# Splitting each 1024-column running maximum into two of 512 columns in a graph kernel

### What does this kernel compute?

```python
# layer 1 (per graph; W_pre acts on [x_i, x_j])
h_mod = einsum('bnme,ed->bnmd', concat(h_i, h_j), W_pre) + b_pre
mean = einsum('bnm,bnmd->bnd', adj, h_mod) / deg
var  = relu(einsum('bnm,bnmd->bnd', adj, h_mod * h_mod) / deg - mean * mean)
mx, mn = max / min of h_mod over the neighbours (adj > 0)
m = concat([mean, mx, mn, sqrt(var + EPS)])
m_all = concat([m, m * log_deg / AVG, m * AVG / log_deg])
x = layernorm(x + concat([x, m_all]) @ W_post + b_post)
# layer 2
m = relu(relu(x @ W1 + b1) @ W2 + b2)
msg = relu(einsum('bij,bjh->bih', adj, m))
gi = msg @ W_ih.T + b_ih ; gh = x @ W_hh.T + b_hh
r, z = sigmoid(i_r + h_r), sigmoid(i_z + h_z)
n = tanh(i_n + r * h_n)
x = layernorm(x + (1 - z) * n + z * x)
```

### What was edited?

Each fold of 1024 columns is issued as two of 512, each half counted by a semaphore of its own (`folded_half`, `folded`) and waiting only for the same half of the fold before it. The bias product of the second layer and of the gates becomes one product over both halves, issued first and ahead of the wait for its other operand; the message products run through all halves of one part before the next part. In the last pair the two roots are taken by ScalarE (Sqrt) and VectorE (reciprocal) instead of a power on GpSimd. All step tables have new numbers; TensorE's first step in the first pair was W_TURN, a transposition by the identity matrix, and is now V, the value products.

```diff
 POOL_STEPS = {
-    ("W_TURN", 0, 0): (-614.65, -714.01, -618.58), ("V", 0, 0): (-536.77, -605.36, -538.33),
+    ("W_TURN", 0, 0): (-584.54, -549.41, -566.47),
+    ("V", 0, 0): (-562.29, -677.64, -565.58), ...
...
-LATE = ("AMP", ..., "YO", "OUT")
+LATE = ("AMP", ..., "YO", "OUT", "ROOTH", "ROOTO")
...
 def m2_product(q, c, past):
-    pe.wait_ge(emptied, through(later(past, pool_step(q, "M1"))))
+    empty(past)
...
+    o = pool_ps[:, c:c + H * P].rearrange("p (h n) -> p h n", h=H)
+    pe.matmul(o, ones_p[:], b_parts[:, 4 * D:6 * D].unsqueeze(1).to_broadcast([P, H, 2 * D]), start=True, stop=False)
+    pe.wait_ge(emptied, through(pool_step(q, "M1")))
     for nh in range(H):
-        pe.matmul(o, m1_t[:, nh * P:(nh + 1) * P], w2_s[:], start=True, stop=False)
-        i = pe.matmul(o, ones_p[:], b_parts[:, 4 * D:6 * D], start=False, stop=True)
+        i = pe.matmul(o[:, nh, :], m1_t[:, nh * P:(nh + 1) * P], w2_s[:], start=False, stop=(nh == H - 1))
...
 def message(q, c, past):
-    pe.wait_ge(m2_rest, q(2, 2))
-    for half in range(H):
-        for n, part in enumerate(parts):
+    for n, part in enumerate(parts):
+        if n:
+            pe.wait_ge(m2_rest, q(2, n))
+        for half in range(H):
...
 def gates(q, c, past, t0):
-    pe.wait_ge(emptied, through(later(past, pool_step(q, "MSG"))))
+    empty(past)
+    o = pool_ps[:, c:c + 2 * 4 * D].rearrange("p (b n) -> p b n", b=2)
+    pe.matmul(o, ones_p[:], b_parts[:, 0:4 * D].unsqueeze(1).to_broadcast([P, 2, 4 * D]), start=True, stop=False)
+    pe.wait_ge(emptied, through(pool_step(q, "MSG")))
...
 def h_squares(q):
+    if q.j == NPAIR - 1:
+        act.activation(blank[:, 1:2], blank[:, 0:1], ACT.Sqrt)
     act.wait_ge(y_h_s, q(1, 1))
     act.activation(squares_h[:], y_h[:], ACT.Square, scale=D ** -0.5).then_inc(squares_h_s, 1)
+    if q.j == NPAIR - 1:
+        act.wait_ge(var_h_s, q(1, 1))
+        act.activation(stats_h[:, 1, :], stats_h[:, 0, :], ACT.Sqrt, bias=eps_col[:]).then_inc(root_h_s, 1)
...          (o_squares in the same way)
 def fold(q, b, i):
-    if i == 1:
-        dve.wait_ge(taken, q(2, b + 1))
-    elif some(n := q(2 * (SLOTS - 1), b * (SLOTS - 1) + i - 1)):
-        dve.wait_ge(folded, n)
+    before = q(2 * (SLOTS - 1), b * (SLOTS - 1) + i - 1)
     dve.wait_ge(selected, burst_of(s) + 1)
-    dve.tensor_tensor(ext[b][:], main_ps[:, c:c + 2 * BANK], ext[b][:], ALU.max).then_inc(folded, 1)
+    for k, done in enumerate((folded_half, folded)):
+        if i == 1:
+            dve.wait_ge(taken, q(2, b + 1))
+        elif some(before):
+            dve.wait_ge(done, before)
+        half = ext[b][:, k * BANK:(k + 1) * BANK]
+        dve.tensor_tensor(half, main_ps[:, c + k * BANK:c + (k + 1) * BANK], half, ALU.max).then_inc(done, 1)
...
+def last_root(q, root_s, root, inverse):
+    dve.wait_ge(root_s, q(2, 1))
+    dve.reciprocal(inverse, root).then_inc(root_s, 1)
```

More of the change, by code:

```diff
@@ L70 @@
 POOL_STEPS = {
[18 rows of a table removed]
+    ("W_GRU", 0, 0): (-596.86, -494.76, -487.87), ("W_TURN", 0, 0): (-584.54, -549.41, -566.47),
[16 rows of a table added]
 }
 SELECT_STEPS = {
[L91 to L94, removed]
@@ L95 @@
-    ("SELECT", 0, 8): (-490.57, -488.04, -477.09), ("SELECT", 0, 9): (-484.73, -486.49, -473.72),
-    ("SELECT", 0, 10): (-480.42, -483.20, -469.48), ("SELECT", 0, 11): (-476.73, -478.67, -466.13),
-    ("SELECT", 0, 12): (-473.79, -473.74, -429.07),
+    ("SELECT", 0, 0): (-538.18, -582.13, -534.61), ("SELECT", 0, 1): (-535.08, -578.32, -531.84),
+    ("SELECT", 0, 2): (-534.11, -569.53, -530.33), ("SELECT", 0, 3): (-530.97, -556.93, -524.16),
+    ("SELECT", 0, 4): (-529.98, -548.76, -520.32), ("SELECT", 0, 5): (-526.73, -544.82, -513.13),
@@ L98 @@
+    ("SELECT", 0, 6): (-520.65, -531.79, -510.48), ("SELECT", 0, 7): (-518.36, -522.57, -505.50),
+    ("SELECT", 0, 8): (-516.38, -521.57, -500.58), ("SELECT", 0, 9): (-510.98, -517.03, -497.07),
+    ("SELECT", 0, 10): (-507.78, -510.94, -485.75), ("SELECT", 0, 11): (-506.29, -510.03, -480.56),
+    ("SELECT", 0, 12): (-501.55, -502.18, -475.28),
 }
 ACT_STEPS = {
-    ("FIRST", 0, 0): (-511.79, -545.22, -506.01), ("STD", 0, 0): (-503.48, -532.38, -516.62),
-    ("STD", 1, 0): (-494.81, -485.64, -471.97), ("FIRST", 1, 0): (-493.97, -499.88, -480.52),
@@ L102 @@
-    ("LOG", 0, 0): (-484.04, -487.90, -470.08), ("SQH", 0, 0): (-460.39, -459.41, -390.60),
-    ("NEW", 0, 0): (-419.07, -425.73, -255.61), ("SQO", 0, 0): (-347.25, -368.12, -86.01),
+    ("FIRST", 0, 0): (-538.72, -584.09, -535.78), ("STD", 0, 0): (-534.12, -547.42, -544.42),
+    ("STD", 1, 0): (-521.85, -536.82, -489.57), ("FIRST", 1, 0): (-521.50, -529.08, -508.39),
+    ("LOG", 0, 0): (-512.12, -508.28, -498.54), ("SQH", 0, 0): (-489.79, -484.66, -448.65),
+    ("NEW", 0, 0): (-446.10, -446.97, -129.17), ("SQO", 0, 0): (-374.17, -393.16, -120.09),
@@ L104 @@
 }
 VECTOR_STEPS = {
[L106 to L126, removed]
+    ("CENTRE_W", 0, 0): (-648.30, -552.68, -439.66), ("TABLE", 0, 1): (-567.21, -682.12, -565.43),
+    ("TABLE", 0, 2): (-554.08, -651.85, -555.73), ("TABLE", 0, 3): (-552.52, -619.52, -554.36),
@@ new lines @@
+    ("TABLE", 0, 4): (-550.58, -618.90, -552.13), ("TABLE", 1, 1): (-549.01, -618.00, -540.86),
+    ("TABLE", 1, 2): (-541.69, -614.95, -538.25), ("FOLD", 0, 1): (-537.39, -593.40, -534.01),
+    ("FOLD", 0, 2): (-536.16, -593.10, -533.21), ("TABLE", 1, 3): (-535.26, -606.78, -537.97),
+    ("FOLD", 0, 3): (-535.02, -584.23, -532.57), ("FOLD", 0, 4): (-534.71, -578.00, -529.98),
+    ("TABLE", 1, 4): (-534.52, -585.66, -536.80), ("FOLD", 0, 5): (-534.35, -573.50, -526.47),
+    ("FOLD", 0, 6): (-534.02, -568.66, -525.05), ("FOLD", 0, 7): (-533.11, -565.55, -520.56),
@@ new lines @@
+    ("FOLD", 0, 8): (-531.99, -561.87, -518.43), ("FOLD", 0, 9): (-531.22, -560.61, -516.55),
+    ("FOLD", 0, 10): (-530.59, -556.30, -515.36), ("FOLD", 0, 11): (-530.37, -556.21, -515.30),
+    ("FOLD", 0, 12): (-525.43, -548.60, -511.62), ("EXT", 0, 0): (-523.40, -542.96, -509.63),
+    ("FOLD", 1, 1): (-521.81, -541.24, -508.95), ("FOLD", 1, 2): (-520.69, -539.22, -507.96),
+    ("EXT", 0, 1): (-517.86, -540.51, -507.31), ("FOLD", 1, 3): (-516.36, -530.75, -503.37),
+    ("FOLD", 1, 4): (-511.56, -523.54, -498.03), ("FOLD", 1, 5): (-509.95, -518.88, -496.90),
@@ new lines @@
+    ("FOLD", 1, 6): (-509.75, -518.28, -495.35), ("FOLD", 1, 7): (-509.48, -513.16, -493.90),
+    ("FOLD", 1, 8): (-507.94, -510.41, -490.28), ("FOLD", 1, 9): (-507.81, -510.04, -487.69),
+    ("FOLD", 1, 10): (-507.65, -510.03, -486.16), ("FOLD", 1, 11): (-506.20, -508.18, -481.62),
+    ("FOLD", 1, 12): (-502.34, -503.12, -481.45), ("EXT", 1, 0): (-500.90, -501.33, -480.04),
+    ("EXT", 1, 1): (-499.73, -500.22, -479.27), ("VARH", 0, 0): (-489.14, -486.32, -451.60),
+    ("JOIN", 0, 0): (-458.39, -608.24, -510.81), ("CENTRE", 0, 0): (-403.56, -413.09, -273.60),
@@ L127 @@
+    ("CENTRE", 0, 1): (-393.97, -399.18, -245.95), ("VARO", 0, 0): (-373.54, -393.52, -245.15),
 }
 GPSIMD_STEPS = {
[L129 to L132, removed]
@@ L133 @@
-    ("AMP", 0, 0): (-466.06, -467.39, -440.70), ("ATT", 0, 0): (-465.78, -464.27, -428.87),
[4 rows of a table removed]
-    ("MINUS", 0, 0): (-412.99, -418.72, -341.82), ("PLUS", 0, 0): (-410.02, -424.62, -292.61),
-    ("ZPART", 0, 0): (-389.50, -407.89, -284.18), ("YO", 0, 0): (-388.98, -392.20, -270.38),
-    ("ROOTO", 0, 0): (-329.35, -357.20, -210.26), ("OUT", 0, 0): (-326.77, -330.76, -143.86),
+    ("BIAS", 0, 0): (-616.24, -667.69, -693.44), ("NARROW", 0, 0): (-591.27, -709.10, -589.70),
+    ("NARROW", 1, 0): (-587.19, -592.46, -584.18), ("STAT", 0, 0): (-534.73, -584.98, -545.29),
@@ new lines @@
+    ("STAT", 0, 1): (-531.97, -557.44, -535.36), ("STAT", 1, 0): (-525.39, -521.62, -510.50),
+    ("STAT", 1, 1): (-522.36, -499.08, -507.92), ("RATT", 0, 0): (-511.50, -492.79, -482.54),
+    ("ATT", 0, 0): (-490.60, -490.43, -466.17), ("AMP", 0, 0): (-488.77, -492.57, -467.95),
[4 rows of a table added]
+    ("MINUS", 0, 0): (-434.28, -434.95, -360.10), ("PLUS", 0, 0): (-433.79, -436.85, -313.12),
+    ("ZPART", 0, 0): (-416.78, -431.06, -330.42), ("YO", 0, 0): (-415.60, -421.88, -295.01),
+    ("ROOTO", 0, 0): (-365.09, -391.55, -228.60), ("OUT", 0, 0): (-354.93, -356.22, -212.40),
@@ L141 @@
 }
 SYNC_STEPS = {
-    ("LOAD_ADJ", 0, 0): (-446.93, -501.22, -414.12), ("LOAD_ADJ", 1, 0): (-425.06, -437.25, -411.62),
-    ("LOAD_X", 0, 0): (-406.10, -520.14, -379.86), ("LOAD_X", 1, 0): (-378.16, -440.19, -370.73),
-    ("STORE", 0, 0): (-137.71, -145.80, -137.11),
+    ("LOAD_ADJ", 0, 0): (-484.30, -578.52, -478.09), ("LOAD_ADJ", 1, 0): (-479.74, -494.33, -454.75),
+    ("LOAD_X", 0, 0): (-454.76, -564.05, -452.31), ("LOAD_X", 1, 0): (-442.33, -460.60, -359.57),
+    ("STORE", 0, 0): (-194.94, -232.40, -99.17),
@@ L177, in in_order @@
     return [(n, Pair(j)) for n, j in sorted(pairs, key=lambda p: place(*p))]
```

(34 more changed lines are left out.)

### What did one profiled run look like?

How to read it: one execution, slowest core, us unless ns; L and a number is a source line. 1 busy time by engine, 2 the same in 40 slices (tenths; PEclk the granted TensorE clock), 3 DMA queues, 4 the chain that set the end, 5 groups by cost and what they waited for, 6 DMA issues and landing times.

```text
span 650.5 us, 16435 instructions
## 1 busy us (share of the span) xinstructions
PE 598.6 (92%) x5733; PEld 410.2 (63%) x5733; DVE 588.4 (90%) x696; ACT 478.4 (74%) x979; POOL 376.8 (58%) x671
## 2 busy tenths in 40 slices
PE   7888999999999999999999999999999999998892
PEld 4565667666666666676666666666666666675541
DVE  4899999999999999999999999999999999999943
ACT  3666676778787878878787877878787786885721
POOL 3714547555565765657575565758566565757351
PEclk7999999999999999999999999999999999999997
DMA  3200101000010101001010100101010100000000
GB/s 101 75 22 3 37 6 38 6 22 22 3 38 13 39 6 30 21 3 46 5 47 5 30 22 17 30 6 47 5 30 7 36 18 6 15 2 10 1 17 17
DMA packets 22844, 14.64 MB, mean 23 GB/s; under 512 B 12266, under 2 KB 22636, under 8 KB 22764
## 3 DMA queue, kind: packets, MB, share of 16 engines
q1 hardware_dynamic: 22602, 13.56, 7.5%
q10 hardware_dynamic: 162, 0.03, 0.0%
HBM read 11.49 MB, written 2.10 MB: 21 GB/s over the span
## 4 chain that ended last, share of the span: by engine, by line
PE 70%; ACT 11%; issue 8%; DVE 8%; DMA 1%; POOL 0%; SPq 0%; POOLq 0%; ACTq 0%; DVEq 0%
PE main_ps L669 28%; DVE ext L1059 7%; PE pool_ps L660 7%; PE pool_ps L648 6%; PE pool_ps L770 5%; PE pool_ps L619 4%; PE pool_ps L707 3%; PE pool_ps L709 3%; PE pool_ps L708 3%; ACT onehot L894 2%; ACT L965 2%; PE pool_ps L753 1%; PE pool_ps L638 1%; PE pool_ps L636 1%; PE pool_ps L728 1%
## 5 line engine op out<-in xcount | busy, mean ns | idle before, releaser
L1059 DVE TENSOR_TENSOR ext<-main_ps,ext 128x1024 f32<-128x1024 f32 x384 | 469.5, 1223 | 33.9 <-PE main_ps L669 16.1
L669 PE MATMUL main_ps<-onehot,tab_t 32*128 32x256 f32 x3328 | 243.8, 403 | 13.7 <-DVE ext L1059 5.7
L669 PEld LDWEIGHTS main_ps<-onehot,tab_t 32*128 32x128 f32 x3328 | 149.7, 184 | 74.0 <-DVE ext L1059 47.8
L894 ACT ACTIVATE onehot<-pool_ps,mbias 128x512 f32<-128x512 f32 (+1 forms) x224 | 145.7, 654 | 35.5 <-PE pool_ps L660 34.1
L660 PE MATMUL pool_ps<-adjt_all,match 128*128 128x256 bf16 x448 | 87.8, 278 | 11.3 <-ACT u_p L910 5.8
L845 ACT ACTIVATE tab_t<-pool_ps 128x512 f32<-128x512 f32 (+1 forms) x128 | 65.8, 514 | 28.5 <-PE pool_ps L648 27.4
L648 PE MATMUL pool_ps<-ident,table 128*128 128x128 f32 x416 | 71.1, 285 | 7.7 <-ACT ms_t L845 5.1
L1071 DVE TENSOR_TENSOR table<-table,c_val 128x104 f32<-128x104 f32 (+3 forms) x128 | 71.7, 561 | 5.2 <-ACT c_val L845 4.9
L660 PEld LDWEIGHTS pool_ps<-adjt_all,match 128*128 128x128 bf16 x448 | 32.9, 97 | 60.3 <-ACT onehot L894 25.5
L648 PEld LDWEIGHTS pool_ps<-ident,table 128*128 128x128 f32 x416 | 46.5, 141 | 29.4 <-ACT onehot L894 15.4
L492 POOL TENSOR_TENSOR r_h<-n_parts,rz 128x256 f32<-128x256 f32 x15 | 11.2, 748 | 72.6 <-ACT n_parts L944 72.6
(11 more groups left out here) (153 smaller groups left out, 957.6 us busy)
## 6 DMA issues: line engine op xcount, KB each, us to landing
adj_f<-in_adj_tr SPq DMA_DIRECT2D x32, 256.0 KB, 2.8
x_t<-in_x_tr SPq DMA_DIRECT2D x32, 64.0 KB, 2.5
out<-y_out SPq DMA_DIRECT2D x32, 64.0 KB, 1.9
match<-in_match SPq DMA_DIRECT2D x1, 448.0 KB, 3.6
w_ext<-in_w_post SPq DMA_DIRECT2D x2, 48.0 KB
w_ms<-in_w_post SPq DMA_DIRECT2D x2, 48.0 KB
ident<-in_ident SPq DMA_DIRECT2D x1, 64.0 KB, 3.3
w_s<-in_w SPq DMA_DIRECT2D x4, 16.0 KB, 2.0
```

The costliest lines, as they stand in the source:

```text
L669: return pe.matmul(main_ps[:, at:at + N], tab_t[b][rows, i * P:(i + 1) * P], onehot[i // 2][rows, t * N:(t + 1) * N], start=True, stop=True)
L894: act.activation(onehot[d][:, 0:n], pool_ps[:, c:c + n], ACT.Relu, bias=mbias[:]).then_inc(emptied, 1)
L1059: dve.tensor_tensor(ext[b][:], main_ps[:, c:c + 2 * BANK], ext[b][:], ALU.max).then_inc(folded, 1)
```

### How long did it take before?

| what | value |
|---|---|
| time, median of 3 | 651.09 us (651.06 to 651.24) |
| profiled execution, own time | 652.27 us |
| its span | 650.5 us |
| TensorE (PE) busy | 598.6 us, 92% |
| VectorE (DVE) busy | 588.4 us, 90% |
| ScalarE (ACT) busy | 478.4 us, 74% |
| GpSimd (POOL) busy | 376.8 us, 58% |
| chain that ended last | PE 70%, ACT 11%, issue 8%, DVE 8% |
| folds on VectorE, line 1059 | 384 of 1223 ns, 469.5 us; 33.9 us idle before them |

### What did the forecast say?

TensorE and VectorE, both nearly full, were taken to bound the steady part. From 651.1 us, 0.7 (start), 0.9 (last root) and 0.2 (gates) gave 649.3, less a little for maxima in runs: 648.9 us, range 642 to 654.5.

### What happened to the run time?

The kernel now needs 0.9% more time.

The changed kernel takes 658.01 us (median of 6 runs, 655.07 to 658.44) against 651.28 us before in the same series: 1.009 times as long (95% interval 1.0069 to 1.0111). The profiled execution took 657.9 us, with a span of 656.1 us, against 652.27 and 650.5; that of the kernel before is itself about 1 us above its median.

The account below looks back on a forecast made before the run.

Parts of the forecast that it names:

- the term for the start: At the kernel's start, TensorE's first step no longer waits for the identity, landing at 6.88 us; worth about 0.7 us.
- The split on VectorE: Folds on VectorE: two halves hold it 1.20 us, against 1.14 or about 1.28 us for a whole; net near zero.
- the gain and loss: VectorE's folds: 0.08 us gained where maxima follow each other, 0.06 us lost where they stand alone, about equally frequent.
- maxima that come in runs: VectorE's maxima directly following each other; a little off the sum for them, from 649.3 to 648.9 us.
- The end: Kernel's end: 0.9 us saved at the root before the scaling and 0.2 us at the gate biases.
- the last root: Last variance's end to scaling's start: 1.59 us becomes about 0.65 with ScalarE root and VectorE reciprocal; 0.9 us saved.
- the gates: At the kernel's end, gate biases issued ahead of their wait save 0.2 us.
- the first root: Near the end, an earlier first root gains nothing, because idle products hold TensorE until 629.96 us.
- The rival: Isolated maxima prevail on VectorE, adding 23 us mostly absorbed by idle time; about 655 us; slower by over 0.2%: 0.23.
- a fraction of a per cent: Steady pairs: the new order of steps can move the period either way by this much.

### Why was the prediction wrong?

I forecast 648.9 us, faster, and 658.0 was measured, slower by 0.9%. The main cause is not the split of the maxima but the new step tables: with the tables of before and everything else changed, the kernel took 651.0 us, 7.0 less. Where the tables cost it, the traces show: in the first pair. The first graph's maximum was done at 39.35 us in both kernels, the second's 6.3 us later than before, and at the end of the span 5.6 us were lost. Which entries of the tables do it was not isolated.

- **The failed step: the term for the start, "the value products come first, worth about 0.7 us".** The value products did start 1.75 us earlier (5.32 instead of 7.07). But I had read one entry of a table in which every entry was new. The steps behind it were worse: TensorE now asked early for an adjacency that GpSimd narrows only behind the bias rows, whose transfer comes late, and waited 3.31 us; then ScalarE's and VectorE's work left it 1.28 and 1.61 us idle. By 39 us nothing was left of the early start, and by 62 us 6.3 us were lost.
- **What I did not have in the sum: the clock.** Behind the idle stretch TensorE was granted half its clock for 10.2 us. Two traces of the new order show its price, one of the changed kernel with whole maxima of 1024 columns put back, one with GpSimd's bias rows made later: from 24 us on TensorE did nearly the same in both, until at 37.4 us only the second fell to half the clock. From the first graph's maximum to the second's it took 22.8 us with the fall and 18.7 without it; the kernel before took 16.6. So by these single traces some 4.1 of the 6.3 us are the clock, and some 2 are the new order at the full clock. Which idle time tips the clock stays open: of those two traces only one fell, and when VectorE's centring of the weights was moved out of the way the clock still fell at the same place, for 3.4 us, and the kernel took 656.35 us. The Trainium skill, "TensorE: Matmul & The Clock Gate", Part 1, says that the clock is set by how busy TensorE has been recently, at one of two levels, 1.2 and 2.4 GHz. The granted clock of 0.50 behind 0.47 us of work between 36 and 39 us agrees.
- **The split on VectorE: the cost right, the sign of the small rest wrong.** I put a half at 0.60 us and the gain and loss near zero, and took 0.4 us off the sum for maxima that come in runs. Four halves took 2.40 us. (A whole maximum that the next one waits for is 1.29 us by the row of five that I read, not 1.28.) The split alone made the kernel 1.4 us slower (652.84 against 651.4), 0.1 us a pair, and taking it out of the changed kernel left 658.45. VectorE's busy time grew by 13.0 us with the split alone (588.4 to 601.4), but most of that was idle time before: the idle time ahead of the maxima fell from 33.9 to 21.9 us. That a small loss is left has a likely reason, which was not tested: two halves take 1.28 us from first start to last end where a whole one takes 1.22, so a slot is given back later; TensorE's waits on folds between 80 and 600 us grew from 0.5 to 2.8 us in total with the split alone.
- **The end: right, and a little more.** I put 1.1 us on it, 0.9 for the last root and 0.2 for the gates. The last root went from 1.59 to 0.65 us as estimated; the gates, from the end of the message's copy to the start of the second sigmoid, from 3.04 to 2.81; the first root gained nothing, since the state was ready 1.8 us before the idle products let TensorE go on. From the last graph's maximum to the end it is 1.5 us less. Just ahead of that, the last graph had lost another 0.5 us against before, in a stretch with 3.4 us at the lower clock.
- **The rival: wrong one.** I named isolated maxima as the strongest way to slower and gave it about 655 us. The time came near that for another reason. What I should have named is that an order of steps, replaced as a whole, can starve the filling of the pipeline. I put the new order at "a fraction of a per cent" in the period, where it was right, and gave the start no price. (Over 14 pairs the changed kernel lost 0.27 us. The split alone lost 1.4 there, and the new order with whole maxima 1.3, so the parts do not add up.)

### What carries over to other kernels?

When a change brings a new order of steps, read the start and the end of each engine's queue entry by entry and ask of each early step what it waits for: this kernel fixes the order of every engine's steps, so the bias rows, whose transfer came late, held up the adjacency behind them in GpSimd's queue, and with it TensorE for 3.3 us. A stretch of a pipeline in which TensorE is half idle can cost twice, once as idle time and once as a lower granted clock in the stretch behind it (here some 2 and 4.1 us). To judge a bundle, put back the largest part whole: giving only the first pair the order of before gave 671.85 us and told little, all tables put back gave 651.0 us and the answer.

### What did the runs show of the hardware?

Two things I had not expected. First, nearly equal work of TensorE from 24 to 38 us did not fix its clock: it was busy for 0.33 us between 36 and 38 us in both traces compared above, and the granted clock behind it was 1.00 in one and 0.50 in the other. Such a kernel scatters: the one with whole maxima put back took 654.6 and 656.1 us at a mean granted clock of 0.985 and 0.986, and 658.4 to 660.1 us in four runs at 0.978, where the kernel before stayed within 651.2 and 653.6 on the same chip. (The link is not perfect: one run of the changed kernel took 656.0 us at 0.979, another 657.9 at 0.980.)

Second, two small instructions of VectorE grew beside GpSimd. In the changed kernel, VectorE's timeline, centring the weights:

```profile
34.43 1.23 DVE L1161 SCALAR_TENSOR_TENSOR w_ext<-w_mean,w_ext 128x192 f32<-128x192 f32 x1
35.58 1.19 DVE L1161 SCALAR_TENSOR_TENSOR w_ms<-w_mean,w_ms 128x192 f32<-128x192 f32 x1
```

while GpSimd, by its timeline, narrowed two adjacencies:

```profile
34.40 2.15 POOL L1307 TENSOR_TENSOR adjt_all<-adj_f,zero 128x512 bf16<-128x512 f32 x2
```

and in the kernel before, where GpSimd's last narrowing had ended at 34.98 us:

```profile
36.67 0.36 DVE L1133 SCALAR_TENSOR_TENSOR w_ext<-w_mean,w_ext 128x192 f32<-128x192 f32 x1
```

1.23 instead of 0.36 us, and 0.36 again when the centring was moved to 42.6 us, where GpSimd stood idle. The three instructions of this kind end 2.81 us after the first one's start, 0.89 before; the 1.9 us more lie just ahead of the last fold of the first graph, for which TensorE waited 1.61 us. The Trainium skill, "SBUF — State Buffer", section "Who interferes with whom", says that a VectorE instruction with two inputs in SBUF contends with a GpSimd instruction that reads SBUF. These rows agree.
